# GpSimd adds no pairs of states, B's rows are split in two parts, and every engine's order is new

**Profiler page.** One profiled execution on the slowest core, in us unless ns is written; L12 is line 12 of the kernel. 1 busy time (PEld: TensorE's weight loads), 2 busy tenths in 40 slices (PEclk: granted clock), 3 DMA queues, 4 the chain that ended last, 5 costly groups with the idle time before them and its releaser, 6 DMA issues.

```text
span 124.5 us, 2614 instructions; the slowest of 8 cores (122.9 to 124.5 us)
## 1 busy us (share of the span) xinstructions
PE 110.0 (88%) x792; PEld 99.7 (80%) x792; DVE 95.0 (76%) x245; ACT 97.7 (78%) x335; POOL 77.7 (62%) x129
## 2 busy tenths in 40 slices
PE   5387999799488998989999999999998999999960
PEld 5175846665366897989999999999997999999960
DVE  3557689998967999999999998999998554313451
ACT  2576899995986999999999789979995348749721
POOL 5014939969598589999999899586976001630000
PEclk9999999999655799999999999999999999999999
DMA  3540198700499999803600000000000000000200
GB/s 84 133 149 0 14 173 271 268 1 8 88 268 232 315 228 309 252 7 95 242 0 11 0 0 0 0 5 0 0 0 5 0 0 5 0 5 0 63 0 21
DMA packets 6685, 10.12 MB, mean 81 GB/s; under 512 B 1560, under 2 KB 3216, under 8 KB 6672
## 3 DMA queue, kind: packets, MB, share of 16 engines
q1 hardware_dynamic: 6252, 9.83, 28.6%
q10 hardware_dynamic: 420, 0.14, 0.4%
HBM read 9.67 MB, written 0.29 MB: 80 GB/s over the span
## 4 chain that ended last, share of the span: by engine, by line
PE 69%; DVE 12%; ACT 5%; POOL 4%; issue 3%; DMA 3%; ACTq 1%; DVEq 0%; POOLq 0%
PE opsum L954 19%; PE hpsum L937 17%; PE ypsum L872 8%; DVE hst L1143 5%; PE hpsum L734 3%; PE ypsum L954 3%; PE vb L937 3%; DMA rows<-in_L_attn_ln_b 3%; POOL pring L509 3%; PE vb L849 3%; PE work L789 2%; ACT decays L624 2%; PE work L896 2%; DVE vb L1117 1%; PE work L894 1%
## 5 line engine op out<-in xcount | busy, mean ns | idle before, releaser
L509 POOL TENSOR_TENSOR pring<-hst,cb 128x512 f32<-128x512 f32 x32 | 40.7, 1276 | 6.7 <-DVE hst L1143 6.1
L624 ACT ACTIVATE decays<-delta,Amat 128x127 f32<-128x127 f32 x128 | 39.9, 394 | 0.0
L1143 DVE TENSOR_TENSOR_SCAN hst<-decays,vb 128x512 f32<-128x512 f32 x32 | 38.2, 1210 | 0.9 <-ACT decays L624 0.8
L672 ACT ACTIVATE hb<-hpsum,late_cols 128x128 f32<-128x128 f32 x112 | 32.3, 368 | 4.0 <-PE hpsum L937 3.7
L954 PE MATMUL opsum<-w,hb 128*128 128x128 f32 x224 | 31.4, 277 | 0.5 <-DVE acc L1198 0.5
L937 PE MATMUL hpsum<-xft,w 128*128 128x128 f32 x224 | 30.3, 276 | 0.0
L954 PEld LDWEIGHTS opsum<-w,hb 128*128 128x128 f32 x224 | 28.0, 192 | 1.0 <-DVE acc L1198 0.9
L937 PEld LDWEIGHTS hpsum<-xft,w 128*128 128x128 f32 x224 | 27.7, 192 | 0.0
L1117 DVE TENSOR_TENSOR vb<-du,vb 128x512 f32<-128x512 f32 x32 | 21.1, 681 | 0.2 <-PE vb L849 0.2
L872 PE MATMUL ypsum<-ident,pring 128*128 128x128 f32 x104 | 17.0, 292 | 1.1 <-POOL pring L509 0.6
L872 PEld LDWEIGHTS ypsum<-ident,pring 128*128 128x128 f32 x104 | 13.3, 151 | 2.3 <-POOL pring L509 0.9
(11 more groups left out here) (139 smaller groups left out, 151.0 us busy)
## 6 DMA issues: line engine op xcount, KB each, us to landing
cb<-c_dram SPq DMA_DIRECT2D x6, 512.0 KB, 6.5
w<-in_L_ffn_W SPq DMA_DIRECT2D x2, 1024.0 KB, 9.8
cb<-c_dram SPq DMA_DIRECT2D x4, 256.0 KB, 6.3
conv_raw<-in_L_attn_conv_w SPq DMA_DIRECT2D x1, 512.0 KB, 4.3
out_x<-xo SPq DMA_DIRECT2D x4, 64.0 KB, 1.6
xs<-in_L_attn_x SPq DMA_DIRECT2D x1, 192.0 KB, 4.0
win<-in_L_attn_W_in ACTq DMA_DIRECT2D x1, 128.0 KB, 2.9
wz<-in_L_attn_W_in SPq DMA_DIRECT2D x1, 128.0 KB, 4.3
```

The costliest lines, as they stand in the source:

```text
L509: pool.tensor_tensor(pring[:, i % RP, :, :, :], hst[:, 2 * p:2 * p + 2, :, :], cb[:, c % CBUF, 2 * p:2 * p + 2, :].unsqueeze(2).broadcast_ ...
L624: act.activation(decays[:, slot(c), n, h, 1:P], delta[:, h, c * P + 1:(c + 1) * P], ACT.Exp, scale=Amat[:, h, n:n + 1]).then_inc(exp_done, 1)
L672: last = act.activation(hb[:, i % HID, f, :], hidden_bank(c, e)[:, f * P:(f + 1) * P], ACT.Relu, bias=late_cols[:, B1C + u:B1C + u + 1])
L1143: dve.tensor_tensor_scan(hst[:, 2 * p:2 * p + 2, :, :].rearrange("p s h t -> p (s h t)"), decays[:, slot(c), 2 * p:2 * p + 2, :, :].rearra ...
```

**Timings so far.**

| what | before |
|---|---|
| median of 3 runs | 125.83 us (125.51 to 125.92) |
| the profiled execution's own time | 126.35 us |
| span of its slowest core (core 6) | 124.5 us |
| spans of all cores | 122.9 to 124.5 us |
| busy, PE / DVE / ACT / POOL | 110.0 / 95.0 / 97.7 / 77.7 us |
| chain that ended last, PE / DVE / ACT / POOL | 69% / 12% / 5% / 4% |

**Reference program.**

```python
def mamba(xn):
    xi, z = split(xn @ W_in)
    xc = silu(causal_conv(xi, conv_w) + conv_b)               # 4 taps
    dt_lo, Bm, Cm = split(xc @ W_xp, [8, 24])
    delta = softplus(dt_lo @ W_dt + dt_bias)
    def step(h, t):                                           # h: 256 x 16
        h = h * exp(delta[t] * A) + (delta[t] * xc[t]) * Bm[t]
        return h, sum_over_states(h * Cm[t])
    y = scan(step) + xc * D_skip
    return (y * silu(z)) @ W_out
def moe(f):
    w = softmax(top_2(f @ W_router + b_router))
    return sum(w[:, e] * (relu(f @ W1[e] + b1[e]) @ W2[e] + b2[e]) for e in range(8))
m = layernorm(x); x = x + layernorm(mamba(ln_affine(m)) + m)
f = layernorm(x); x = x + layernorm(moe(f))
```

**Modification.** PAIRED is all zero: add_pair does nothing, and each of the 32 steps gives TensorE four transposes. split_xdbl copies all 128 rows of x_dbl to SBUF (xdc grows from 48 to 128 rows) and splits only chunk 1 from PSUM; split_late splits chunks 2 and 3 from the copy, and chunk 2's first fill_drive waits for it. KEEP goes from 6 to 8 matmuls on zeros. All order tables are new. The new entries later_input and split_b1 are read by no code.

```diff
-KEEP = 6
-PAIRED = [[0, 0, 0, 0, 0, 0, 0, 0],
-          [1, 0, 1, 0, 1, 1, 1, 0],
-          [0, 1, 0, 1, 1, 0, 1, 0],
-          [1, 1, 0, 0, 1, 0, 0, 0]]
+KEEP = 8
+PAIRED = [[0]*8,[0]*8,[0]*8,[0]*8]
...
-    'keep': [32, 33, 34, 36, 37, 38, 39, 40, 41, 47, 48, 49],
+    'keep': [23, 28, 29, 32, 38, 39, 41, 42, 43, 45, 46, 47],
...
-    'sum_states': [8, 10, 11, 16, 17, 25, 27, 28, 44, 53, 58, 59, 70, 71, 79, 80, 89, 95, 98, 110, 112, 124, 130,
-                   131, 147, 154, 156, 176, 177, 180, 184, 186],
+    'sum_states': [7, 13, 14, 17, 21, 22, 30, 31, 40, 48, 51, 59, 66, 71, 76, 77, 89, 96, 97, 104, 120, 128, 130,
+                   131, 151, 155, 169, 170, 178, 179, 180, 183],
...
 VECTOR = {
-    'split_xdbl': [21],
+    'split_xdbl': [22],
+    'split_late': [23],
+    'later_input': [56, 81],
...
-    'drive': [0, 1, 6, 8, 11, 15, 16, 22, 25, 26, 27, 34, 40, 43, 44, 51, 52, 58, 60, 65, 74, 79, 82, 84, 91, 98,
+    'drive': [0, 1, 4, 8, 12, 13, 18, 20, 26, 27, 28, 36, 37, 46, 47, 48, 57, 60, 63, 65, 76, 83, 88, 89, 95, 99,
...
-    'scan': [4, 5, 10, 13, 14, 18, 20, 24, 31, 32, 37, 41, 48, 49, 54, 55, 59, 63, 68, 71, 78, 86, 90, 93, 96, 105,
+    'scan': [5, 7, 10, 11, 15, 17, 21, 25, 33, 34, 40, 43, 44, 53, 54, 55, 61, 70, 71, 74, 80, 87, 93, 96, 100, 106,
...
-        xdc = sb("xdc", [C_ROW + NST, T])
+        xdc = sb("xdc", [XR, T])
...
-                        if c < 2:
+                        if c < 3:
                             pe.wait_ge(xd_ready, c + 1)
...
-                dve.tensor_copy(xdc[:, group(g)], work[0:C_ROW + NST, 0:n]).then_inc(xdc_ready, 1)
+                dve.tensor_copy(xdc[:, group(g)], work[0:XR, 0:n]).then_inc(xdc_ready, 1)
                 dve.wait_ge(parity_made, 1)
+                split_rows(g, span(g), work[0:XR, 0:P], work[LOW_ROW:XR, 0:P])
+
+            def split_rows(g, columns, rows_in, low_in):
                 for s in range(2):
-                    dve.tensor_scalar(xd[:, s, group(g)], work[0:XR, 0:n], parity[:, s:s + 1], None, ALU.mult).then_inc(xd_high, 1)
+                    dve.tensor_scalar(xd[:, s, columns], rows_in, parity[:, s:s + 1], None, ALU.mult).then_inc(xd_high, 1)
                 for s in range(2):
                     dve.wait_ge(xd_high, 2 * g + s + 1)
-                    low = xd[LOW_ROW:XR, s, group(g)]
-                    last = dve.scalar_tensor_tensor(out=low, in0=work[LOW_ROW:XR, 0:n], scalar=parity[LOW_ROW:XR, s:s + 1],
+                    low = xd[LOW_ROW:XR, s, columns]
+                    last = dve.scalar_tensor_tensor(out=low, in0=low_in, scalar=parity[LOW_ROW:XR, s:s + 1],
                                                     in1=low.bitcast(F32), op0=ALU.mult, op1=ALU.subtract)
                 last.then_inc(xd_ready, 1)
+
+            def split_late():
+                dve.wait_ge(xdc_ready, 2)
+                split_rows(2, slice(2 * P, T), xdc[:, 2 * P:T], xdc[LOW_ROW:XR, 2 * P:T])
...
+                for k in due(VECTOR["split_late"], at):
+                    split_late()
```

More of the change, by code:

```diff
@@ L23 @@
 JOINT = 4
-KEEP = 6
-PAIRED = [[0, 0, 0, 0, 0, 0, 0, 0],
[3 rows of a table removed]
+KEEP = 8
+PAIRED = [[0]*8,[0]*8,[0]*8,[0]*8]
 TENSOR = {
[L31 to L34, removed]
+    'fill_drive': [0, 1, 2, 4, 8, 9, 11, 15, 24, 25, 27, 35, 36, 49, 54, 55, 68, 70, 72, 78, 91, 92, 95, 107, 114,
+                   125, 129, 134, 140, 146, 162, 164],
+    'conv_in': [3, 5, 12, 16],
+    'gate_in': [10, 19],
     'x_dbl': [18],
-    'time_steps': [21],
+    'time_steps': [20],
     'turn_later': [26],
-    'keep': [32, 33, 34, 36, 37, 38, 39, 40, 41, 47, 48, 49],
-    'skip': [7, 43, 84, 146],
-    'sum_states': [8, 10, 11, 16, 17, 25, 27, 28, 44, 53, 58, 59, 70, 71, 79, 80, 89, 95, 98, 110, 112, 124, 130,
-                   131, 147, 154, 156, 176, 177, 180, 184, 186],
[L42 to L47, removed]
[6 rows of a table removed]
+    'keep': [23, 28, 29, 32, 38, 39, 41, 42, 43, 45, 46, 47],
+    'skip': [6, 37, 87, 139],
+    'sum_states': [7, 13, 14, 17, 21, 22, 30, 31, 40, 48, 51, 59, 66, 71, 76, 77, 89, 96, 97, 104, 120, 128, 130,
+                   131, 151, 155, 169, 170, 178, 179, 180, 183],
+    'turn_y': [33, 81, 135, 186],
+    'project_out': [34, 86, 138, 189],
+    'turn_f': [44, 100, 152, 199],
+    'router': [50, 103, 156, 202],
+    'turn_weights': [63, 117, 173, 214],
+    'output_biases': [67, 122, 177, 222],
[6 rows of a table added]
                239, 240],
@@ L56 @@
 SCALAR = {
-    'decay': [0, 1, 2, 3, 4, 5, 6, 7, 8, 9, 10, 11, 12, 13, 14, 15, 22, 24, 25, 26, 29, 30, 31, 33, 34, 36, 37, 38,
-              40, 41, 42, 50, 51, 53, 54, 58, 59, 60, 61, 62, 64, 69, 71, 73, 76, 79, 80, 85, 89, 93, 96, 97, 99,
-              100, 103, 104, 114, 115, 116, 117, 122, 123, 130, 131],
+    'decay': [0, 1, 2, 3, 4, 5, 6, 7, 8, 9, 10, 11, 12, 13, 14, 15, 24, 25, 26, 27, 29, 30, 31, 32, 34, 35, 36, 38,
+              39, 41, 42, 43, 44, 50, 51, 53, 56, 58, 60, 61, 62, 65, 66, 70, 71, 72, 76, 78, 79, 85, 94, 97, 98,
+              100, 101, 102, 104, 107, 108, 116, 117, 123, 124, 129],
     'silu': [16, 17],
@@ L62 @@
     'step_size': [20, 21],
[L63 to L73, removed]
@@ L74 @@
-    'deviation_o': [137, 144, 157, 168],
+    'first_decay': [22, 23, 59],
+    'turn_y': [28, 69, 103, 135],
+    'deviation_out': [33, 73, 109, 137],
+    'deviation_in': [37, 77, 112, 140],
+    'turn_f': [40, 80, 115, 143],
+    'route_exps': [45, 86, 121, 147],
+    'turn_weights': [54, 92, 130, 153],
+    'begin_sum': [57, 95, 132, 154],
+    'relu': [46, 47, 48, 49, 52, 55, 63, 64, 67, 68, 74, 75, 81, 82, 83, 84, 87, 88, 89, 90, 91, 93, 96, 99, 105,
+             106, 110, 111, 113, 114, 118, 119, 120, 122, 125, 126, 127, 128, 131, 133, 134, 136, 138, 139, 141, 142,
+             144, 145, 146, 148, 149, 150, 151, 155, 158, 159, 160, 161, 162, 163, 164, 165, 166, 167],
@@ L75 @@
+    'deviation_o': [152, 156, 157, 168],
 }
 VECTOR = {
-    'split_xdbl': [21],
-    'copy_later': [118],
-    'drive': [0, 1, 6, 8, 11, 15, 16, 22, 25, 26, 27, 34, 40, 43, 44, 51, 52, 58, 60, 65, 74, 79, 82, 84, 91, 98,
-              101, 102, 116, 122, 124, 128],
-    'add_carry': [2, 3, 7, 9, 12, 17, 19, 23, 28, 29, 35, 38, 45, 46, 47, 53, 56, 61, 66, 69, 76, 81, 87, 92, 94,
-                  100, 103, 110, 119, 125, 126, 130],
-    'scan': [4, 5, 10, 13, 14, 18, 20, 24, 31, 32, 37, 41, 48, 49, 54, 55, 59, 63, 68, 71, 78, 86, 90, 93, 96, 105,
-             108, 113, 120, 127, 131, 132],
@@ new lines @@
+    'split_late': [23],
+    'later_input': [56, 81],
+    'copy_later': [139],
+    'drive': [0, 1, 4, 8, 12, 13, 18, 20, 26, 27, 28, 36, 37, 46, 47, 48, 57, 60, 63, 65, 76, 83, 88, 89, 95, 99,
+              101, 111, 113, 117, 125, 126],
+    'add_carry': [2, 3, 6, 9, 14, 16, 19, 24, 29, 30, 31, 38, 42, 49, 50, 52, 59, 66, 67, 69, 78, 85, 91, 94, 97,
+                  104, 105, 114, 119, 120, 129, 130],
+    'scan': [5, 7, 10, 11, 15, 17, 21, 25, 33, 34, 40, 43, 44, 53, 54, 55, 61, 70, 71, 74, 80, 87, 93, 96, 100, 106,
+             108, 118, 123, 127, 132, 133],
@@ L95 @@
+    'gate': [32, 64, 102, 135],
+    'residual': [35, 73, 109, 138],
+    'add_input': [39, 75, 112, 141],
+    'experts_input': [41, 79, 115, 142],
+    'top_two': [45, 84, 122, 145],
+    'softmax': [51, 90, 128, 148],
+    'add_expert': [58, 62, 68, 72, 77, 82, 86, 92, 98, 103, 107, 110, 116, 121, 124, 131, 134, 136, 137, 140, 143,
+                   144, 149, 150, 152, 153, 154, 156, 157, 158, 160, 162],
+    'output_stats': [146, 147, 151, 163],
+    'output': [155, 159, 161, 164],
 }
 GPSIMD = {
-    'diagonals': [4, 10, 13, 14, 22, 23, 24, 25, 26, 31, 32, 81, 85, 88, 91, 92],
@@ L98 @@
[L98 to L106, removed]
@@ L107 @@
-    'mask': [47, 72, 95, 108],
-    'weights': [50, 75, 99, 109],
-    'shift_input': [82, 93, 110, 112],
+    'split_b1': [81],
+    'diagonals': [12, 13, 35, 41, 42, 43, 47, 53, 54, 61, 66, 68, 80, 86, 109, 110],
+    'skip_term': [2, 15, 56, 84],
+    'step_input': [17, 21, 63],
+    'residual_input': [22, 39, 50, 52],
+    'carry': [20, 26, 44, 71, 74, 88],
+    'multiply_c': [0, 3, 5, 7, 9, 11, 16, 19, 24, 27, 29, 31, 36, 40, 46, 49, 57, 59, 62, 65, 69, 76, 78, 82, 85, 89,
+                   91, 93, 97, 100, 102, 104],
@@ L110 @@
+    'add_pair': [1, 4, 6, 8, 10, 14, 18, 23, 25, 28, 30, 32, 37, 45, 48, 55, 58, 60, 64, 67, 73, 77, 79, 83, 87, 90,
+                 92, 96, 98, 101, 103, 111],
+    'top_two': [33, 70, 94, 105],
+    'mask': [34, 72, 95, 106],
+    'weights': [38, 75, 99, 107],
+    'shift_input': [51, 108, 112, 113],
 }
```

**Predicted.** A chain of short waits was to bound the kernel up to about 45 us, then TensorE. +2.7 - 1.5 - 1.2 = 0.0, leaning 0.1 us fast, gave 125.7 us, between 124.1 and 127.4.

**Outcome.** Change in run time: -0.69%.

| what | before | after |
|---|---|---|
| median | 125.88 us (4 runs, 125.51 to 125.92) | 124.97 us (4 runs, 124.81 to 124.98) |
| ratio after / before, 95% interval | | 0.9931 [0.9911, 0.9951] |
| span of the slowest core, profiled execution | 124.5 us (core 6) | 123.2 us (core 0) |
| spans of all cores | 122.9 to 124.5 us | 122.3 to 123.2 us |
| busy, PE / DVE / ACT / POOL | 110.0 / 95.0 / 97.7 / 77.7 us | 109.6 / 94.5 / 97.5 / 69.1 us |

A forecast was written before the change was run, and what follows sets the result against it.

The forecast's parts named there:

- TensorE is the limit from about 45 us on: From about 45 us TensorE bounds the kernel, busy 10.00 us of 10 at 80 to 90 and 100 to 110 us.
- Up to about 45 us a chain of a scan, a product of GpSimd and 12 transposes sets the time: Up to about 45 us this chain of short waits, all of chunk 0, sets when TensorE gets its first expert products.
- 24 more transposes cost 2.7 us, all on the path: Twelve pairs no longer added give TensorE two more transposes each; at 0.44 us per four, 24 cost 2.7 us.
- The first expert product comes 1.5 us earlier: End of the first chain: smaller first split, drive 7 moved and two sums out of the batch bring it 1.5 us ahead.
- two sums leaving that batch: Two sums of states leave chunk 0's batch of 12 transposes, which ran 2.57 us at half clock; part of 1.5 us.
- a drive moved into idle time: Drive 7 moves into idle time in front of the split; part of the 1.5 us, with no size of its own.
- The split gives little, since its late half stands right behind it: Ahead of xd_ready some 1.1 us goes, but the late split takes most back before chunk 0's last scan.
- 1.2 us of TensorE's waits for adds and scans go: TensorE's wait for a GpSimd add and part of its idle spots near 49 and 95 us go: 1.2 us.
- The wait of 0.65 us for an add: TensorE's wait for an add of GpSimd at 53 us, 0.65 us, counted within the 1.2 us that goes.
- The way to the other side, 127.3 us, if the earlier start only turns into waits: Earlier start becomes waits for VectorE, busy 9.57 of 10 us at 80 to 90 us; 2.7 us stay; slower 0.38.

The follow-up runs named there:

- with the clock held: Kernel before, the sums of steps 5 and 6 moved right behind time_steps and five matmuls on zeros added: 124.44 us, ratio 0.9892.
- with the clock held and no pairs: Kernel before, two sums moved, five matmuls on zeros added and PAIRED all zero: 125.84 us, ratio 0.9963.

**Why the time fell, and where the prediction was right and wrong.**

**The main cause is TensorE's clock.** In the kernel before, on the slowest core, TensorE had 0.47 us of work between 30.9 and 31.9 us; then its granted clock went from 1.00 (2.4 GHz) to 0.50 (1.2 GHz), it stood still until 33.3 us, and the clock stayed at half until 42 us, through the last sums of chunk 0, its projection and what follows. The change puts sums of states and matmuls on zeros into that place, and the clock stays at 1.00. Moving two sums and adding five matmuls on zeros in the kernel before, and nothing else, took it from 126.02 to 124.44 us (ratio 0.9892 [0.9863, 0.9921]), more than the whole change (125.88 to 124.97 us, 0.9931 [0.9911, 0.9951]). Taking the eight matmuls on zeros out of the kernel after made it 127.35 us: the clock was at half from 36 to past 49 us. The Trainium skill's page "TensorE: Matmul & The Clock Gate", section "What's actually happening", says that the throttled clock is the default and that activity releases it. The traces agree: 0.50 behind the thin stretch before, 1.00 with the stretch filled. In the new orders the moved sums don't hold the clock without the zeros; in the old orders neither was tried without the other.

**How the half clock cost time.** From about 29 us to the first expert product the limit is ScalarE, which computes decays; what else delays it there, the kernel pays in full. In the kernel before, on the slowest core, it had to wait 0.90 us for TensorE's turned y and 0.61 us for the statistics behind TensorE's projection: 1.51 us, most of the 1.74 us that holding the clock gave. On core 4, with its short half clock, it waited 0.55 us, and on core 0, with a middle one, 0.24 and 0.61 us. With the clock held it is busy for 12.87 of 13.00 us there and waits for nothing, so a still faster TensorE should give little more.

**The cores show it too.** The time is that of the slowest core. In the profiled execution of the kernel before, the half clock lasted about 3 us on cores 1, 4 and 5, 7 us on cores 0 and 7, and 10 us on cores 2, 3 and 6. Two stretches on core 4 before (the granted clock is the third number from the end):

```profile
33.00:36.30 3.30, 2.81 (x13) 2.41 (x12) 2.20 (x7) 3.29 (x13) 3.12 (x5) 0.50 0.99 348
36.60:40.00 3.40, 2.83 (x18) 2.46 (x17) 3.32 (x9) 3.10 (x12) 3.32 (x6) 1.00 0.98 283
```

From the copy of x_dbl, just ahead of all this, to the end of the last output instruction the first three cores took 92.7 to 92.8 us, the next two 93.0 and the last three 93.7. After, all eight took 92.7 to 92.8 us. So the change gains only where the half clock had lasted long. The clock is not the whole spread of the spans (122.9 us on core 4, 124.5 us on core 6): the copy itself came 0.56 us later on core 6.

**The whole sum.** From the copy to the first expert product it was 16.35 us before; with the clock held 14.61; after 15.46. From there to the end it was 77.38 us before; 77.32 with the clock held; 78.75 with the clock held and no pairs; 77.26 after. So holding the clock gave 1.80 us, and the missing pairs cost 1.43 us. What is left of the change is above all the new orders, as the split gained nothing: they cost 0.85 us ahead of the first expert product and give 1.49 us behind it. Together that is -1.0 us, against -0.9 us in the medians. So without the clock's part the change would be a loss of about 0.8 us, by this sum.

**Where the 0.85 us are.** The traces show it. With the clock held in the old orders ScalarE computes 24 decays (0.29 us each) between its last table load and the copy that the routing needs (xft); in the new orders it computes 26, which makes that copy 0.58 us later. TensorE then does four transposes ahead of the first expert product, where the old orders have one spread of a row of B; the product follows the start of xft after 1.02 us instead of 0.75 us, 0.27 us more. No run changed these two places alone.

Point by point:

- *TensorE is the limit from about 45 us on.* Right. It is busy for 10.00 of 10 us at 80 to 90 and at 100 to 110 us before and after, and from the first expert product to the end it takes 77.4 and 77.3 us.
- *Up to about 45 us a chain of a scan, a product of GpSimd and 12 transposes sets the time.* That was only the first part. The turn and the projection at half clock followed, and what they held up was ScalarE, which is the limit there once the clock is held.
- *24 more transposes cost 2.7 us, all on the path.* The size of the work was right, 0.11 us each, but not the place: only 16 of them came behind the first expert product, 1.8 us. With no pairs as the only edit to the kernel before, 22 did, 2.4 us of work, and the stretch grew by 1.2 us, because waits shrank.
- *The first expert product comes 1.5 us earlier.* It came 0.9 us earlier, and the mechanism was missed. The forecast named the half clock only as the state in which 12 transposes had run, and put the gain on two sums leaving that batch, on the split and on a drive moved into idle time. Only one sum left the batch (four transposes; eight still stand there), and the split gave nothing. The forecast didn't say that the clock might stay up, which is worth 1.74 us here. The new orders gave back 0.85 us of it.
- *The split gives little, since its late half stands right behind it.* Right: with one split in the kernel after, 15.50 us from the copy to the first expert product against 15.46 us with two. The late half takes back all that the first one saves: the last scan of chunk 0 starts 3.33 us behind the copy with two splits and 2.83 us with one.
- *1.2 us of TensorE's waits for adds and scans go.* More went, about 1.7 us by an estimate: 16 more transposes are 1.8 us of work there and one spread of a row of B fewer is 0.2 us, and yet the stretch from the first expert product to the end became 0.1 us shorter. TensorE's idle time there went from 1.46 us (75.55 - 74.09) to 0.79 us (75.35 - 74.56); the rest must be short waits inside its busy time, as the same 224 matmuls of layer2 hold it 30.3 instead of 31.4 us. The wait of 0.65 us for an add, which the forecast used, is that of a weight load; TensorE's matmuls waited 0.41 us.
- *The way to the other side, 127.3 us, if the earlier start only turns into waits.* It didn't happen. But two near relatives lie there: the kernel after without its zeros (127.35 us) and with the pairs put back (127.05 us).

The forecast of 125.7 us leaned to the right side; the measured 124.97 us is 0.7 us below it. That it came so near was partly luck: the main cause wasn't in it, and the errors partly cancelled. Against +2.7, -1.5 and -1.2 us stand, by the estimates above, about +1.6 (16 transposes more and one spread of a row of B fewer), -0.9 and -1.7 us. The term that was mis-sized most is the cost of the transposes behind the first expert product, 2.7 us forecast and 1.8 us of work there.

**The parts don't work one by one.** No pairs in the old orders costs 0.9% (127.03 us), and pairs in the new orders costs 2.1 us against after (127.05 us), since GpSimd is busy 9.82 of 10 us at 50 to 60 us and TensorE waits 4.4 us for it. Orders and pairs fit each other.

**The smaller edit is the better one.** The old orders with the clock held, 0.9892 [0.9863, 0.9921], and the whole change, 0.9931 [0.9911, 0.9951], have intervals that touch. In the profiled executions it is clear: from the copy to the end the first takes 91.9 to 92.1 us on all eight cores, the second 92.7 to 92.8 us. The new orders with pairs only where GpSimd has time weren't tried.

**What to carry to other kernels.**

Look at the granted clock in stretches of 1 us before anything else where TensorE waits in the middle of a kernel, on every core: a stretch with little work, around 31 to 33 us here, came with 3 to 10 us at half clock, though a single idle microsecond elsewhere did not always do so. Ask also which engine is the limit once the clock holds. Fill such a gap with work that is due anyway and with matmuls on zeros, and test that part alone before a larger change. When work moves between engines, count how much of it lands in the stretch where the new engine is full, and try the move with the orders made for it as well as without.

**What the runs showed of the hardware that was not expected.**

- **The half clock begins and ends at different times on the cores of one execution.** In the kernel before it began between 30.9 us (core 2) and 34.3 us (core 0) and lasted about 3 us on three cores, 7 on two and 10 on three. The kernel's time is that of the slowest core.
- **An idle microsecond doesn't always bring the clock down.** Without its zeros the new kernel did 0.16 us of work from 32 to 33 us on core 2 and kept 1.00; the clock fell only at about 35.6 us.
- **A split from SBUF is cheaper than one from PSUM.** VectorE's multiplication of rows in the kernel after (durations in ns, lowest, median, highest):

```profile
L1082 DVE TENSOR_SCALAR xd<-work,parity x4: 340/342/342, 11.5 to 29.2; 128x128 fp32r<-128x128 f32 x4
L1082 DVE TENSOR_SCALAR xd<-xdc,parity x2: 344/348/352, 30.3 to 30.5; 128x256 fp32r<-128x256 f32 x2
```

256 columns from SBUF take 348 ns, as long as 128 from PSUM (342 ns). The Trainium skill's page "VectorE: DVE Perf Modes", section "Mode 2×_2P — use both read ports for one tensor", says that an fp32 instruction with one tensor source in SBUF can use both read ports, and that PSUM has only one; the trace agrees. In this kernel it gains nothing: the multiplications of the two parts take 0.60 + 0.61 us, those of the single split 1.13 us.
